# A chunk's output product issued one step later in a gated delta-rule stage

## The diff under test

The output product of chunk c leaves slot 3c+2. It is issued in slot 3(c+1)+2 ahead of that chunk's wait for V' and its state increments; the one of chunk 7 is issued in slot 1 of the next visit. What follows from it moves one or two slots later on ScalarE, GpSimd and VectorE, and on TensorE the turn of the first half goes from slot 19 to slot 20 and its four projections from slots 21, 22, 22, 23 to 22, 22, 23, 23.

```diff
+            def intra(i, c):
+                if c == 0:
+                    pe.wait_ge(itl[i % 2], 32 * (i // 2 + 1))
+                    pe.wait_ge(blank, i + 1)
+                pe.wait_ge(seeded, 14 * i + 2 * min(c + 1, NCH - 1))
+                at = (c % 4) * HD
+                mm = nc.tensor.matmul(OI[c // 4][:, at:at + HD], ITB[i % 2][:, c, :], VP[c % 2][:, :], start=False,
+                                      stop=True, skip_group_check=True)
+                if c % 4 == 3:
+                    mm.then_inc(oi, 1)
...
                 if sub == 2:
+                    if c > 0:
+                        intra(i, c - 1)
                     pe.wait_ge(vpc, NCH * i + c + 1)
...
-                    if c == 0:
-                        pe.wait_ge(itl[i % 2], 32 * (i // 2 + 1))
-                        pe.wait_ge(blank, i + 1)
-                    else:
-                        pe.wait_ge(seeded, 14 * i + 2 * c)
-                    mm = nc.tensor.matmul(OI[c // 4][:, at:at + HD], ITB[i % 2][:, c, :], VP[c % 2][:, :], start=False,
-                                          stop=True, skip_group_check=True)
-                    if c % 4 == 3:
-                        mm.then_inc(oi, 1)
...
                         rec(j, n)
-                        if n == 19:
+                        if n == 20:
                             turn_output(2 * j)
                     if j + 1 < VISITS:
                         back(j + 1, n)
+                    if j > 0 and n == 1:
+                        intra(j - 1, NCH - 1)
...
-                    if j < VISITS and n in (21, 22, 23):
-                        for u in ((0,), (1, 2), (3,))[n - 21]:
+                    if j < VISITS and n in (22, 23):
+                        for u in ((0, 1), (2, 3))[n - 22]:
                             project_output(2 * j, u)
...
# ScalarE: squares of a half (two steps) and the copy of its turned tile
-                        if n in (13, 14, 20):
-                            output(2 * j, (13, 14, 20).index(n))
+                        if n in (15, 16, 21):
+                            output(2 * j, (15, 16, 21).index(n))
...
-                    if j > 0 and n in (1, 2, 8):
-                        output(2 * j - 1, (1, 2, 8).index(n))
+                    if j > 0 and n in (2, 3, 8):
+                        output(2 * j - 1, (2, 3, 8).index(n))
...
# GpSimd: power and normalizing
-                        if n == 15:
+                        if n == 17:
                             output(2 * j)
-                    if j > 0 and n == 3:
+                    if j > 0 and n == 4:
                         output(2 * j - 1)
...
# VectorE: gating, mean of squares, adding to X
-                    if j > 0 and n in (0, 3, 13):
-                        output(2 * j - 1, (0, 3, 13).index(n))
+                    if j > 0 and n in (1, 4, 13):
+                        output(2 * j - 1, (1, 4, 13).index(n))
...
-                        if n in (12, 15):
-                            output(2 * j, (12, 15).index(n))
+                        if n in (14, 17):
+                            output(2 * j, (14, 17).index(n))
```

More of the change, by code:

```diff
@@ L2325, in back @@
                     turn_values(n // 23)
+            def intra(i, c):
[8 more added lines that the diff above has]
+                    mm.then_inc(oi, 1)
             def rec(i, n):
                 c, sub = divmod(n, 3)
-                kq, at = KQ[i % 3], (c % 4) * HD
+                kq = KQ[i % 3]
                 if sub == 0 and c > 0:
```

## What the kernel has to compute

```python
for c in range(8):                               # chunk_step
    v_prime = v_c - kcd_c @ state                # kcd_c, v_c: products with the inverse
    inter   = (q_c @ state) * exp(g)
    out     = inter + intra_c @ v_prime
    state   = state * exp(g_last) + (k_c * kd_c).T @ v_prime
core = rmsnorm(out * silu(z)) * norm_weight
x    = x + core @ W_out
```

## Baseline

| what | before |
|---|---|
| time, median of 3 runs | 4070.37 us (4068.49 to 4078.22) |
| span of the profiled execution | 4072.6 us |
| TensorE busy over the span | 3653.7 us (90%) |
| VectorE busy over the span | 2514.0 us (62%) |
| ScalarE busy over the span | 2300.2 us (56%) |
| GpSimd busy over the span | 1347.4 us (33%) |
| TensorE busy, 2600 to 3000 us | 384.58 us |
| granted clock, 2600 to 3000 us | 1.00 of full speed |

### Its profile

The page is one execution under the profiler, slowest core; times in us unless marked ns, Lnnn a source line. Parts: engine busy times, 40 slices in busy tenths (PEclk is TensorE's granted clock), DMA queues, the critical chain, the costliest instruction groups (busy, mean ns, idle before and its releaser), DMA issues. The chain is left out here.

```text
span 4072.6 us, 70925 instructions
## 1 busy us (share of the span) xinstructions
PE 3653.7 (90%) x23298; PEld 2667.5 (65%) x23298; DVE 2514.0 (62%) x6521; ACT 2300.2 (56%) x6156; POOL 1347.4 (33%) x1749
## 2 busy tenths in 40 slices
PE   7989988898894998979999999999999999968878
PEld 4555545565553555558888888888888888845444
DVE  4762468888424899956666666666666666632632
ACT  3741157777213776756777766777677677622222
POOL 0010000000001345445565565555555556221221
PEclk8999989999995999989999999999999999979879
DMA  2010100000102766653333334333333333122002
GB/s 82 2 36 1 51 1 2 2 2 2 34 1 84 214 217 217 217 179 70 85 84 75 86 79 88 76 86 89 76 86 89 70 84 83 39 97 75 17 32 91
DMA packets 548040, 305.63 MB, mean 75 GB/s; under 512 B 394656, under 2 KB 509536, under 8 KB 545632
## 3 DMA queue, kind: packets, MB, share of 16 engines
q1 hardware_dynamic: 544608, 292.71, 26.6%
q0 software_dynamic: 3072, 8.39, 0.6%
HBM read 183.35 MB, written 117.62 MB: 74 GB/s over the span
## 5 line engine op out<-in xcount | busy, mean ns | idle before, releaser
L2457 ACT ACTIVATE d_heads_output<-d_heads_chain,d_GALL 64x128 f32<-64x128 f32 x896 | 296.3, 331 | 289.5 <-PE d_heads_chain L2333 265.4
L2605 DVE SCALAR_TENSOR_TENSOR d_heads_S<-d_heads_S,d_GALL,d_heads_chain 128x128 f32<-128x128 f32 x768 | 232.9, 344 | 348.8 <-PE d_heads_chain L2352 345.4
L2596 DVE SCALAR_TENSOR_TENSOR d_heads_UU<-d_heads_chain,d_GALL,d_heads_VB 64x128 f32<-64x128 f32 x896 | 312.1, 348 | 183.7 <-PE d_heads_chain L2333 169.2
L2352 PEld LDWEIGHTS d_heads_chain<-d_heads_VP,d_heads_KD 128*128 128x128 f32 x1792 | 244.4, 190 | 189.6 <-ACT d_heads_VP L2461 182.9
L2352 PE MATMUL d_heads_chain<-d_heads_VP,d_heads_KD 128*128 128x128 f32 x1792 | 306.2, 293 | 65.3 <-ACT d_heads_VP L2461 59.9
L637 ACT ACTIVATE b_heads_PR<-b_heads_sc,b_heads_NM 128x128 f32<-128x128 f32 (+3 forms) x512 | 269.3, 534 | 114.5 <-DVE b_heads_NM L701 114.3
L2537 POOL TENSOR_TENSOR d_heads_RM<-d_heads_MS,d_heads_mhalf 128x4 f32<-128x4 f32 x128 | 130.0, 1015 | 515.6 <-DVE d_heads_MS L2621 514.1
L2532 POOL TENSOR_TENSOR d_heads_KD<-d_heads_KR,d_GALL 128x512 f32<-128x512 f32 x256 | 261.2, 1042 | 110.9 <-ACT d_heads_KR L2421 110.9
L2275 PE MATMUL d_heads_value<-d_heads_WVZ,all_XT 128*128 128x256 f32 x1024 | 296.1, 382 | 1.0 <-DVE d_heads_CY L2580 1.0
L2461 ACT ACTIVATE d_heads_VP<-d_heads_chain,d_GALL 128x128 f32<-128x128 f32 x512 | 187.2, 366 | 193.8 <-PE d_heads_chain L2345 175.2
L2580 DVE SCALAR_TENSOR_TENSOR d_heads_CY<-d_heads_value,d_CW,d_heads_CY 128x511 f32<-128x511 f32 (+2 forms) x384 | 286.5, 746 | 12.0 <-ACT d_heads_CY L2414 3.3
(11 more groups left out here) (351 smaller groups left out, 8447.3 us busy)
## 6 DMA issues: line engine op xcount, KB each, us to landing
d_kq<-d_front_KQ SPq DMA_DIRECT2D x64, 768.0 KB, 4.3
d_heads_KQ<-d_kq SPq DMA_DIRECT2D x64, 768.0 KB, 5.5
d_front_GR<-d_grows SPq DMA_DIRECT2D x32, 512.0 KB, 6.4
d_it<-d_front_LI SPq DMA_DIRECT2D x64, 256.0 KB, 2.1
d_l<-d_front_LI SPq DMA_DIRECT2D x64, 256.0 KB, 2.7
d_heads_KQ<-d_kq SPq DMA_DIRECT2D x64, 256.0 KB, 6.0
d_heads_ITB<-d_it SPq DMA_DIRECT2D x128, 128.0 KB, 2.9
d_heads_WVZ<-w_d_qkvz SPq DMA_DIRECT2D x32, 256.0 KB, 5.5
```

What stands on the lines that cost most here:

```text
L2352: nc.tensor.matmul(R[h][:, HD:2 * HD], KD[i % 2][:, c, h, :], VP[c % 2][:, :], start=True, stop=True).then_inc(st, 1)
L2457: nc.scalar.activation(OI[c // 4][other, (c % 4) * HD:(c % 4 + 1) * HD], R[h][other, 0:HD], ACT.Copy, scale=GALL[other, i // BATCH, i % BA ...
L2596: stt(UU[own, :], R[h][own, 0:HD], GALL[own, i // BATCH, i % BATCH, NGE, c:c + 1], VB[i % 2][own, c, :], ALU.mult, ALU.add).then_inc(uu, 1)
```

## Measured

Slower: a run takes 3.3% more time than it did.

| what | before | after |
|---|---|---|
| time, median of 4 runs each | 4071.30 us | 4204.65 us (4199.25 to 4214.37) |
| span of the profiled execution | 4072.6 us | 4212.5 us |
| TensorE busy over the span | 3653.7 us (90%) | 3723.0 us (88%) |
| VectorE busy over the span | 2514.0 us | 2509.4 us |
| ScalarE busy over the span | 2300.2 us | 2289.8 us |

The change makes the program slower: ratio 1.0326, 95% interval 1.0311 to 1.034. The same matmuls run (23298 records in both), so the 133.4 us are time in which TensorE waits or in which its records take longer. Over 64 visits 133.4 us are 2.1 us a visit.

A forecast was written before the change was run, and what follows sets the result against it. TensorE, nearly full, and its loop with three other engines were taken to bound the kernel about equally. Losses of 1.33 us against 0.88 gained gave 0.45 us a visit, 29 us over 64 visits: 4099 us, 8 in 10 between 4058 and 4132.

The forecast's parts named there:

- TensorE and the loop through the other engines take about the same time: Stage walking the gated chunks: at each chunk TensorE's work and its loop with three other engines take about equal time.
- The output product ahead of the state products: Chunks 1, 2, 3 and 5: the product fills TensorE's hold, gaining about 0.22 us each, 0.88 us a visit.
- The turn leaves the hold of chunk 6: Chunk 6, TensorE's wait before the state products: a hold of 0.4 us instead of 0.18, loss 0.22 us.
- TensorE idles 0.43 us and does the projection later: Chunk 7, 1.31 us gap between key and inverse product: an output projection leaves, 0.88 us of work remains, 0.43 us idle.
- Gating and squares of the second half cross into the next visit: Next visit's chunk 1: late gating delays the key product some 0.3 us; squares ahead of V' cost perhaps 0.1 us.
- Gating of the first half ahead of UU in chunk 5: Gating on VectorE, now behind chunk 4's state update, costs about 0.2 us a visit.
- the later state product of chunk 4: Chunk 4: its state product comes later, a loss of 0.08 us a visit.
- The way to the other side: VectorE and ScalarE slack absorbs gating and squares, projection finds another gap: near 4050 us; chance of over 0.3% faster 0.22.

## Looking back

### Why the direction was right and the size was wrong

The main cause of the slowdown is the end of the first half's output in its late slots: the turn one slot later, ScalarE's copy of it one slot later and behind two gate activations, and the projections pushed out of the gap before chunk 7's product with the inverse. With the first half's output back in its old slots and the rest of the change kept, the program took 4075.60 us; with this end alone put late again, 4188.22 us: 112.6 us. The whole change took 4204.65 us against 4071.30.

Point by point:

- **"TensorE and the loop through the other engines take about the same time": held.** TensorE did the same work (23298 matmul records in both), and 0.22 us saved at one step of the loop was lost again at the next where VectorE's chain ended last, as the next point shows.
- **The output product ahead of the state products saves about 0.22 us in chunks 1, 2, 3 and 5, 0.88 us a visit: right in mechanism, under half in size.** The stretch from state products to the next key product did fall (1.21 to 0.98 us in chunks 1 and 5, 1.21 to 1.06 in chunk 2, 1.20 to 0.95 in chunk 3). The prediction did not ask what ends the stretch behind. In chunks 2 and 4 VectorE has a 0.74 us convolution step between state and UU, so the time from key product to product with the inverse grew from 1.37 to 1.60 us there and took back 0.22 us each from the gains of chunks 1 and 3; 0.07 us of chunk 5's came back in chunk 6. By the averaged starts 0.33 us of the 0.88 stayed. With only six products moved (chunks 0, 1, 2, 4, 5 and 6) and everything else in its old place the program took 4045.21 us against 4072.02, which is 0.42 us a visit.
- **The turn leaves the hold of chunk 6, which becomes 0.4 us, loss 0.22 us: right.** The hold, TensorE's wait ahead of chunk 6's state products, was 0.41 us (the output product is out by 2786.38, the state products start at 2786.79), and the turn's 0.44 us came behind it. From state products to key product of chunk 7 it took 1.42 us in 39 of 45 visits, against 1.21 before; in the other six the clock had fallen, which brings the mean to 1.55.
- **"TensorE idles 0.43 us and does the projection later": this is the step that failed.** It priced the projection's own time and took its input as ready. From chunk 7's product with the inverse to the next visit the time went from 2.24 to 3.52 us, 1.28 us and not 0.43. The 0.85 us on top are the wait for the copy: it stood in ScalarE's queue behind the chunk's seed and two gate activations and ran at 2789.92 us, though the turn was issued by 2787.77. (The profile lists 0.57 us of it as idle; the 0.85 go by the starts, which hold the modelled end of the matmul before and the slower start as well.) With the copy put ahead of the two activations and nothing else changed the program took 4167.93 us, 36.7 us less, and the stretch 2.96 us: the moved projection and about 0.29 us of wait. The 0.43 us of idle time ahead of chunk 7's product with the inverse came as forecast (2789.08 to 2789.51 us).
- **Gating and squares of the second half cross into the next visit, 0.3 + 0.1 us: the first right, the second too small.** The stretch up to chunk 1's key product grew by 0.26 us (2.19 to 2.45), the one from there to chunk 1's state products by 0.26 too (2.29 to 2.55); with the second half restored the latter was 2.32. With that half restored alone the program took 4169.22 us, 35.4 us less or 0.55 us a visit, which includes the chunk 7 product put back.
- **Gating of the first half ahead of UU in chunk 5 costs 0.2 us: right; the later state product of chunk 4 costs 0.08 us: too small.** The stretch from key product to product with the inverse of chunk 5 took 1.77 us with the gating late and 1.55 with it early. In chunk 4 TensorE has no hold ahead of the state products, so the product put there cost its full 0.22 us (1.16 to 1.38). All of the first half's changes except its late end make 129.0 - 112.6 = 16.4 us together.
- **The way to the other side, slack that absorbs the tail and a time near 4050 us: it did not happen with the tail moved.** A time of that size, 4045.21 us, came only where the tail was not moved.

In short, 29 us were forecast and 133.4 measured, 0.45 and 2.08 us a visit. By the averaged starts 0.85 us of the difference are the copy's wait (54 us in 64 visits) and 0.55 us the part of the gain that did not stay (35 us). Chunk 1's stretch with the squares (0.16 us more than forecast) and chunk 4's state products (0.14 us more) are most of the rest, next to small terms of both signs. Of the 0.85 us, the order of the copy behind the two activations was shown to cost 0.57 us a visit; how the other 0.28 us split between the seed ahead of the copy and the later slots of turn and copy stays open.

### What to carry to other kernels

In a schedule of slots, moving a consumer one slot later moves it to another place in every engine's queue: look up what now stands ahead of it there, since a 0.6 us copy behind a seed that waits and two activations cost 0.85 us, and the projection that moved with it only 0.43. Work that fills a hold is free only in that hold; moved behind it, it costs its full time (0.44 us for the turn here), and what is put into the hold instead saves no more than its own length (0.22 us). And a gain of 0.2 us on one engine of a balanced loop is kept only if the chain on the other engines gets shorter in the same place; in chunks 2 and 4 here it did not.

### What the runs showed of the hardware

A matmul group that starts after a wait costs more issue time than one that follows without: the four records of the state products took 0.55 us from start to the next group after a hold (2798.21 to 2798.76 us in the kernel after, 2801.85 to 2802.40 in the kernel before) and 0.44 us without one. The rows are of the kernel after, TensorE's timeline:

```profile
2794.34 0.61 PE L2365 MATMUL d_heads_chain<-d_heads_VP,d_heads_KD 128*128 128x128 f32 x4
2794.78 0.60 PE L2253 MATMUL d_heads_value<-all_XT,d_heads_WVZ 128*128 128x256 f32 x2
...
2798.21 0.71 PE L2365 MATMUL d_heads_chain<-d_heads_VP,d_heads_KD 128*128 128x128 f32 x4
2798.76 0.60 PE L2253 MATMUL d_heads_value<-all_XT,d_heads_WVZ 128*128 128x256 f32 x2
```

The sign in the timeline is the group's length, 0.71 instead of 0.61 us. So each of these holds costs 0.1 us beyond the idle time, and a busy share of 90% holds part of it.

The granted clock can fall for a moment inside a stretch whose mean reads 1.00, as that of 2600 to 3000 us does for the kernel after. In six of its visits the clock fell from 1.00 to 0.50 behind a hold of TensorE of 1.4 us (0.50 from 2371 to 2373 us in one of them, where the four matmul records of the turn took 0.85 us and not 0.44), and each time the visit became 1.3 us longer. The same hold stood in six more visits without a fall, so the hold alone does not decide it; what does is not shown.
